# A decoder block in one kernel: constants in two loads, first norms ahead of the weights, first queries formed on chip, last expert's output in two halves

### Which function is being tuned?

```python
# 1: RWKV mixing
k_in = x * mix_k + prev_x * (1.0 - mix_k)              # the same for v_in and r_in
key, value = einsum('btc,dc->btd', k_in, wk), einsum('btc,dc->btd', v_in, wv)
wkv = _wkv_scan(key, value, time_decay, time_first)    # log-space scan along the tokens
y = einsum('btc,dc->btd', sigmoid(receptance) * wkv, wo)
# 2: cross attention, 16 heads of 8
scores = einsum('bhid,bhjd->bhij', x @ Wq, ctx @ Wk) * scale     # masked by the context's mask
y = (softmax(scores) @ (ctx @ Wv)) @ Wo
# 3: eight experts of 128 -> 512 -> 128, all of them run, weighted by a 1.5-entmax router
gates = entmax_bisect(xt @ Wr + br)
h = relu(einsum('td,edf->etf', xt, W1) + b1[:, None, :])
y = einsum('etd,te->td', einsum('etf,efd->etd', h, W2) + b2[:, None, :], gates)
```

### What does the change do?

- `pack` is loaded in two pieces: the first holds the identity, the five columns and the three mixing weights (517 of 981 columns), the second the rest. Steps wait for the piece that they read.
- VectorE forms the mixing weights after the first chunk's two norms, and TensorE waits for each of the three weights by itself.
- The mask is loaded and negated in the layout 16 partitions x 77 instead of 1 x 1232. The zeros for the three key slots go out in three DMAs, each behind the keys of the slot before, instead of one.
- The first chunk's queries no longer go through DRAM. ScalarE repeats `Wq`'s columns three times for each quarter (`wq3`), four matmuls write the queries to `bank_z` in the stacked arrangement, ScalarE copies 96 rows to `q_stack` in two operations, and VectorE subtracts on the 32 rows of the low part, in two.
- The last expert of the last group forms its output in two halves of 256 tokens in two banks (`bank_y` and `bank_s[1]`); copy, transposes, weighted additions and store follow for each half.
- All place numbers are drawn anew.

```diff
-for _name, _n in (("ident", P), ("vmask", NV * H), ("cols", 5), ("wkT", C), ("wvT", C),
-                  ("wrT", C), ("woT", C), ("Wq", C), ("Wo", C), ("Wr", E), ("b1", NS), ("b2", E)):
+for _name, _n in (("ident", P), ("cols", 5), ("wkT", C), ("wvT", C), ("wrT", C), ("vmask", NV * H),
+                  ("woT", C), ("Wq", C), ("Wo", C), ("Wr", E), ("b1", NS), ("b2", E)):
+HEAD = PACK["vmask"][0]
...
     "sync": {
-        "query": (15, 26, 42, 45, 51, 62, 69, 76),
-        "ask": (17, 27, 43, 46, 53, 63, 70, 79),
+        "query": (None, 25, 40, 43, 50, 59, 69, 76),
+        "ask": (None, 26, 41, 44, 51, 60, 70, 77),
...
     "tensor": {
-        "warm": (4, 12, 20, 24, 25, 26, 27, 30, 31, 32, 33, 34, 40, 42, 43, 48, 60, 61, 78, 82),
+        "warm": (1, 2, 9, 17, 26, 27, 29, 30, 31, 36, 37, 38, 42, 51, 59, 60, 61, 72, 78, 87),
-        "scores": (35, 36, 37, 41, 46, 47, 54, 55, 88, ...
+        "scores": (23, 25, 34, 39, 43, 46, 50, 56, 89, ...
-        "hidden": (80, 81, 85, 87, 91, ...
+        "hidden": (80, 81, 84, 86, 90, ...
...
     "vector": {
-        "query": (47, 99, 165, 204, 244, 315, 360, 402),
-        "peak": (67, 69, 71, 74, 77, 78, 83, 85, 119, ...
+        "query": (51, 98, 166, 206, 244, 315, 362, 400),
+        "peak": (52, 54, 70, 72, 75, 77, 80, 85, 120, ...
-        "turn2": (109, 111, 172, 173, 210, ...
+        "turn2": (108, 110, 171, 174, 210, ...
...
 sync:
-            sp.dma_start(pk[:, :], pack).then_inc(pack_in, 16)
+            sp.dma_start(pk[:, 0:HEAD], pack[:, 0:HEAD]).then_inc(pack_in, 16)
+            sp.dma_start(pk[:, HEAD:PACKED], pack[:, HEAD:PACKED]).then_inc(pack2_in, 16)
...
-            sp.dma_start(mask_u8[:, :], mask.broadcast_to([P, B * M])).then_inc(small_in, 16)
+            sp.dma_start(mask_u8[3 * HC:3 * HC + B, :], mask.rearrange("o (b m) -> (o b) m", m=M)).then_inc(small_in, 16)
...
-                    sp.dma_start(k_spill.rearrange("k (p n) -> p k n", p=P), zeros.rearrange("p (o n) -> p o n", o=1)
-                                 .broadcast_to([P, KEY_SPILLS, KEY_SLOT // P])).then_inc(zeros_out, 16)
+                    sp.dma_start(k_spill[0].rearrange("(p n) -> p n", p=P), zeros).then_inc(zeros_out, 16)
...
+                    if i + 1 < KEY_SPILLS:
+                        sp.dma_start(k_spill[i + 1].rearrange("(p n) -> p n", p=P), zeros).then_inc(zeros_out, 16)
...
+                    if g == G - 1:
+                        sp.wait_ge(last_done, 1)
+                        at = slice(START[g] + second_half[0], START[g] + SIZES[g])
+                        sp.dma_start(out[:, at, :], resid[:, at, :]).then_inc(stored, 16)
...
 scalar:
+            act.wait_ge(pack2_in, 16)
+            nc.scalar.activation(wq3[:, :, :, :], part("Wq").rearrange("p (r q o) -> p q o r", q=NQ, o=1)
+                                 .broadcast_to([P, NQ, 3, HC]), ACT.Copy).then_inc(wq_ready, 1)
...
+            def first_query():
+                for h in range(2):
+                    act.wait_ge(first_q, h + 1)
+                    nc.scalar.activation(q_stack[0:3 * HC, 0, 2 * h:2 * h + 2, :],
+                                         bank_z[h][0:3 * HC, 0:2 * NC].rearrange("r (q n) -> r q n", q=2), ACT.Copy)\
+                        .then_inc(first_hi, 1)
...
+                if i == E * G - 1:
+                    for h, part_of in enumerate(halves(g)):
+                        at = slice(part_of[0] * T, (part_of[-1] + 1) * T)
+                        act.wait_ge(y_full, i + 1 + h)
+                        nc.scalar.activation(yT[:, i % 2, at], last_banks[h][:, 0:len(part_of) * T], ACT.Identity,
+                                             bias=part("b2")[:, e:e + 1]).then_inc(y_ready, 1)
+                    return
...
 vector:
-                    ins = v.tensor_scalar(w_before[:, i, :], part(name), mix_c[:, i:i + 1], None, ALU.mult)
-                ins.then_inc(dve_const, 1)
+                    v.tensor_scalar(w_before[:, i, :], part(name), mix_c[:, i:i + 1], None, ALU.mult)\
+                        .then_inc(dve_const, 1)
...
-                v.tensor_scalar(masks, mask_u8[3 * HC:KS, :], -1.0, MASKED, ALU.add, ALU.mult).then_inc(mask_ready, 1)
+                v.tensor_scalar(masks, mask_u8[3 * HC:3 * HC + B, :], -1.0, MASKED, ALU.add, ALU.mult).then_inc(mask_ready, 1)
...
 (stats)
-                if (k, g) == (0, 0):
-                    weights()
 (norm)
+                if k == 0 and i == CHUNKS[0] - 1:
+                    weights()
...
+            def first_query():
+                for h in range(2):
+                    dve.wait_ge(first_hi, h + 1)
+                    lo = q_stack[2 * HC:3 * HC, 0, 2 * h:2 * h + 2, :]
+                    v.tensor_tensor(lo, bank_z[h][2 * HC:3 * HC, 0:2 * NC].rearrange("r (q n) -> r q n", q=2),
+                                    lo.bitcast(F32), ALU.subtract).then_inc(first_lo, 1)
...
+                if (g, e) == (G - 1, E - 1):
+                    moved(add(shared_bank(st), halves(g)[0]), st)
+                    dve.wait_ge(last_full, 1)
+                    add(bank_s[0], halves(g)[1]).then_inc(last_done, 1)
...
 tensor:
-            pe.wait_ge(dve_const, 1)
 (project)
+                if g == 0:
+                    pe.wait_ge(dve_const, i + 1)
...
+            def first_query():
+                pe.wait_ge(wq_ready, 1)
+                for q in range(NQ):
+                    ins = mm(bank_z[q // 2][0:3 * HC, q % 2 * NC:(q % 2 + 1) * NC],
+                             wq3[:, q, :, :].rearrange("p s r -> p (s r)"), xT2_2[:, 0, :], start=True, stop=True)
+                    if q % 2:
+                        ins.then_inc(first_q, 1)
...
 (down)
+                if n >= G * NS - FT:
+                    pe.wait_ge(scores_read, NQ * B)
+                    for bank, some in zip(last_banks, halves(g)):
+                        cut, to = slice(some[0] * T, (some[-1] + 1) * T), slice(0, len(some) * T)
+                        hi, lo = hid_hi[:, n % HIDS, cut], hid_lo[:, n % HIDS, cut]
+                        mm(bank[:, to], w2_lo[:, at], hi, start=(s % FT == 0), stop=False)
+                        mm(bank[:, to], w2_hi[:, at], hi, start=False, stop=False)
+                        ins = mm(bank[:, to], w2_hi[:, at], lo, start=False, stop=(s % FT == FT - 1))
...
 (gated)
+                if n == E * G - 1:
+                    fill_done(turn_y(shared_bank(st), halves(st[1])[0]), st)
+                    pe.wait_ge(y_ready, n + 2)
+                    turn_y(bank_s[0], halves(st[1])[1]).then_inc(last_full, 1)
```

More of the change, by code:

```diff
@@ L120 @@
     "sync": {
[L121 to L124, removed]
-        "query": (15, 26, 42, 45, 51, 62, 69, 76),
-        "ask": (17, 27, 43, 46, 53, 63, 70, 79),
-        "store": (77, 78, 82, 83, 84),
+        "load": (0, 3, 6, 9, 13, 14, 16, 17, 18, 22, 23, 31, 33, 34, 35, 38),
@@ L133 @@
[L133 to L137, removed]
[5 rows of a table removed]
+        "stats0": (0, 1, 2, 3, 7, 8, 17, 18),
+        "exponent": (None, 4, None, None, None, 10, None, None, None, 14, None, None, None, 22, None, None, None, 30,
+            None, None, None, 98, None, None, None, 125, None, None, None, 134, None, None),
@@ L143 @@
+        "denominator": (5, 13, 21, 29, 73, 110, 128, 148),
+        "split": (6, 9, 12, 15, 16, 19, 20, 24, 25, 26, 37, 44, 46, 51, 61, 72),
+        "stats1": (11, 23, 47, 71, 93, 124, 144, 156),
+        "stats2": (27, 28, 54, 55, 79, 88, 104, 107, 122, 139, 149, 153, 178, 187, 191, 195),
+        "hidden": (31, 32, 33, 34, 35, 36, 38, 39, 40, 42, 43, 45, 48, 49, 50, 52, 53, 56, 57, 58, 59, 60, 62, 63,
[5 rows of a table added]
             202, 203, 204, 205, 206, 208, 209, 210, 211, 212, 213, 214, 215, 216, 217, 218, 219, 220, 221, 222, 223,
@@ L154 @@
[L154 to L166, removed]
@@ L167 @@
-        "hidden": (76, 77, 81, 82, 84, 85, 88, 89, 98, 99, 106, 113, 118, 120, 126, 132, 134, 135, 136, 142, 144,
[5 rows of a table removed]
+        "turn0": (0, 8, 11, 25, 31, 41, 82, 339),
+        "key": (1, 14, 21, 36, 68, 232, 293, 346),
+        "value": (2, 10, 15, 38, 78, 265, 314, 358),
+        "exp": (3, 4, 5, 6, 18, 20, 26, 27, 30, 37, 39, 40, 61, 62, 72, 73, 79, 80, 124, 161, 255, 264, 266, 273,
+            327, 328, 330, 331, 354, 355, 373, 395),
+        "receptance": (7, 22, 23, 35, 70, 270, 301, 353),
@@ new lines @@
+        "keys": (9, 16, 17, 55, 75, 113, 122, 208, 226, 278, 281, 329, 362, 408, 416, 462),
+        "split": (12, 13, 19, 29, 32, 42, 44, 52, 54, 65, 69, 107, 112, 123, 141, 153),
+        "turn1": (24, 63, 131, 193, 245, 334, 388, 429),
+        "query": (28, 66, 136, 198, 249, 340, 392, 432),
+        "scores": (33, 34, 46, 47, 50, 51, 57, 58, 91, 93, 97, 98, 108, 109, 114, 116, 166, 167, 174, 175, 179, 180,
+            185, 187, 227, 228, 233, 234, 243, 247, 250, 252, 283, 286, 292, 296, 306, 307, 320, 321, 359, 368, 369,
+            370, 376, 378, 389, 393, 417, 420, 437, 442, 443, 444, 465, 466, 471, 472, 481, 490, 496, 497, 506, 507),
@@ new lines @@
```

(162 more changed lines are left out.)

95 lines of the change are left out of this document (30 added, 65 removed), and 64 rows, old and new, of the table PLACES.

### Where does the old version spend its time?

The page is one execution under the profiler, slowest core; times in us unless marked ns, Lnnn a source line. Parts: engine busy times, 40 slices in busy tenths (PEclk is TensorE's granted clock), DMA queues, the critical chain, the costliest instruction groups (busy, mean ns, idle before and its releaser), DMA issues.

```text
span 358.1 us, 7150 instructions
## 1 busy us (share of the span) xinstructions
PE 328.9 (92%) x2040; PEld 285.6 (80%) x2040; DVE 266.4 (74%) x766; ACT 283.4 (79%) x650; POOL 250.3 (70%) x296
## 2 busy tenths in 40 slices
PE   0776698998999999999999999999999999999994
PEld 0554596898889989998888889888888887888873
DVE  6999999999898887789679786797546425776213
ACT  1443486998999998898979987698798994999991
POOL 2576675867987664666887766777566583998892
PEclk9999999999999999999999999999999999999999
DMA  6637544406611231431026202231230000000000
GB/s 208 161 91 179 159 139 128 132 5 163 160 32 25 96 77 46 108 79 16 1 62 162 55 11 89 67 71 49 73 90 2 0 2 0 30 2 1 1 2 29
DMA packets 32937, 25.10 MB, mean 70 GB/s; under 512 B 23073, under 2 KB 27649, under 8 KB 32898
## 3 DMA queue, kind: packets, MB, share of 16 engines
q1 hardware_dynamic: 32898, 24.64, 25.9%
HBM read 18.22 MB, written 6.41 MB: 69 GB/s over the span
## 4 chain that ended last, share of the span: by engine, by line
PE 71%; DVE 17%; issue 4%; DMA 3%; POOL 2%; ACT 1%; SPq 1%; DVEq 0%; POOLq 0%
PE bank_z L1325 8%; PE bank_y L1340 8%; PE bank_y L1342 7%; PE bank_z L1327 7%; PE bank_y L1341 7%; PE bank_z L1326 7%; PE bank_o L1277 5%; PE bank_m L1260 4%; PE bank_m L1353 4%; PE bank_s L1251 2%; DVE xn_mix L920 2%; PE bank_o L1281 2%; PE bank_m L1204 1%; PE bank_m L1205 1%; DMA pk<-pack 1%
## 5 line engine op out<-in xcount | busy, mean ns | idle before, releaser
L619 POOL TENSOR_TENSOR hid_lo<-hid,hid_hi 128x512 fp32r<-128x512 f32 (+1 forms) x160 | 172.3, 1086 | 60.9 <-ACT hid L816 55.4
L812 ACT ACTIVATE hid_hi<-bank_z,pk 128x512 fp32r<-128x512 f32 (+1 forms) x160 | 96.8, 605 | 13.9 <-PE bank_z L1327 8.1
L816 ACT ACTIVATE hid<-bank_z,pk 128x512 f32<-128x512 f32 (+1 forms) x160 | 96.7, 604 | 0.3
L1340 PE MATMUL bank_y<-hid_hi,w_lo 128*128 128x512 f32 (+1 forms) x160 | 62.5, 390 | 0.0
L1325 PE MATMUL bank_z<-x_hi,w_lo 128*128 128x512 f32 (+1 forms) x160 | 61.7, 386 | 0.6 <-DVE x_lo L931 0.4
L1168 DVE SCALAR_TENSOR_TENSOR resid<-bank_m,gates,resid 128x128 f32<-128x128 f32 x128 | 36.5, 342 | 33.0 <-PE bank_m L1353 32.8
L1327 PE MATMUL bank_z<-x_hi,w_hi 128*128 128x512 f32 (+1 forms) x160 | 55.9, 349 | 0.0
L1341 PE MATMUL bank_y<-hid_hi,w_hi 128*128 128x512 f32 (+1 forms) x160 | 55.8, 349 | 0.0
L1342 PE MATMUL bank_y<-hid_lo,w_hi 128*128 128x512 f32 (+1 forms) x160 | 55.8, 349 | 0.0
L1326 PE MATMUL bank_z<-x_lo,w_hi 128*128 128x512 f32 (+1 forms) x160 | 55.8, 349 | 0.0
L1070 DVE TENSOR_REDUCE smax<-bank_s 128x4 f32<-128x308 f32 x64 | 29.7, 468 | 8.3 <-PE bank_s L1251 8.1
(11 more groups left out here) (125 smaller groups left out, 651.9 us busy)
## 6 DMA issues: line engine op xcount, KB each, us to landing
k_stack<-k_spill SPq DMA_DIRECT2D x16, 308.0 KB, 3.8
w_raw<-w SPq DMA_DIRECT2D x16, 256.0 KB, 3.0
q_stack<-q_spill SPq DMA_DIRECT2D x8, 384.0 KB, 3.3
k_stack<-k_spill SPq DMA_DIRECT2D x16, 154.0 KB, 3.8
q_spill<-q_parts SPq DMA_DIRECT2D x8, 256.0 KB, 2.1
k_spill<-k_parts SPq DMA_DIRECT2D x64, 19.2 KB, 1.8
resid<-x SPq DMA_DIRECT2D x8, 128.0 KB, 4.3
q_spill<-q_parts SPq DMA_DIRECT2D x8, 128.0 KB, 2.0
```

The source lines that it names most:

```text
L619: nc.gpsimd.tensor_tensor(hid_lo[:, i % HIDS, 0:n], hid[:, i % HS, 0:n], hid_hi[:, i % HIDS, 0:n].bitcast(F32), ALU.subtract).then_inc(hid ...
L812: nc.scalar.activation(hid_hi[:, i % HIDS, 0:n], z, ACT.Relu, bias=bias)
L816: nc.scalar.activation(hid[:, i % HS, 0:n], z, ACT.Relu, bias=bias).then_inc(hid_ready, 1)
L1340: mm(y, w2_lo[:, at], hi, start=(s % FT == 0), stop=False)
```

### How long did it take before?

| | |
|---|---|
| time, median of 3 runs | 359.47 us (358.74 to 359.59) |
| profiled execution, its own time | 359.92 us |
| its span | 358.1 us |
| granted TensorE clock, mean | 0.999 |
| PE busy | 328.9 us (92%) |
| PE weight loads busy | 285.6 us (80%) |
| ACT busy | 283.4 us (79%) |
| DVE busy | 266.4 us (74%) |
| POOL busy | 250.3 us (70%) |

### What happened to the run time?

The edit hardly moved the run time (-0.3%).

The changed kernel takes 357.85 us (median of 15 runs, 357.40 to 359.22) against 359.06 us before (15 runs, 357.99 to 360.14). The ratio is 0.997 (95% interval 0.9961 to 0.9979), which is 1.2 us less. The execution profiled after the change took 357.42 us with a span of 355.6 us. The one before took 359.92 us with a span of 358.1 us. So the two traces lie 2.5 us apart although the medians lie 1.2 us apart, and some of what a comparison of the two shows belongs to the spread between executions.

A forecast was written before the change was run, and what follows sets the result against it. TensorE was taken to bound 75 to 350 us and VectorE 8.2 to 42.2 us, so only the ends could gain. Start 1.2, first queries 0.8 and tail 1.0 us sum to 3.0 us, giving 356.4 us, range 354.0 to 358.8.

The forecast's parts named there:

- the new start: Kernel start, up to the first queries: norms, smaller first load and small mask, less added subtractions, together 1.2 us sooner.
- the first queries: First chunk's queries kept on chip instead of through DRAM: earlier scores fill gaps only, counted as 0.8 us saved.
- the tail: Kernel end after TensorE stops: with copy, transposes and gating halved, the last half takes 1.0 us less.
- the norms ahead of the weights: Start, VectorE: 0.5 us of work falls into its 1.52 us wait for the constants.
- the smaller load: Start: the smaller first load of constants lands sooner, estimated at 0.7 us.
- the small mask: Start: mask operation 77 elements wide instead of 1232 in one partition (0.80 us), saving 0.7 us.
- the queries' subtractions: First queries on VectorE: two operations of about 0.5 us replace one of 0.41 us, giving back 0.7 us at most.
- that work hardly changes: TensorE's work from 75 to 350 us, busy 271.56 of 275 us: the change can only act on the two ends.

### Why was the prediction wrong?

The direction was right. The size was not: 3.0 us were forecast (1.2 for the new start, 0.8 for the first queries, 1.0 for the tail) and 1.2 us came. **The measured gain is the halved tail**, the last expert's output in two halves. With this output made whole again, the changed kernel took 359.07 us against 358.91 us for the kernel before (ratio 1.0017, 1.0000 to 1.0034). The halved tail alone took 358.18 us (0.9984, 0.9968 to 1.0000), and in the traces it shortens the end by 1.1 us. **The step that failed is counting what start and first queries save, 2.0 us, as time saved at the end of the kernel: it came to nothing.**

The two ratios multiply to 1.0001 and not to the 0.997 that was measured on the whole change. That 0.3% is a little more than the intervals allow, and it stays unexplained.

- **The tail (1.0 us forecast): right.** The stretch from the last product to the end of the span went from 5.44 to 4.36 us, and to 4.32 us with the tail alone. The split matmuls cost nothing: from the start of the last hidden step to the last product it is 4.55 us whole and 4.57 us halved.
- **The start (forecast: 1.2 us for the norms ahead of the weights and the smaller load, 0.7 us for the small mask, less 0.7 us for the queries' subtractions): the term was mis-sized, and its mechanism was partly wrong.** The prediction let the first norms fill VectorE's wait for the constants. But the norms need `rstd`, which GpSimd has ready only at 5.2 us, so VectorE waits 1.20 us for that instead, and the weights, now behind the norms, start at 6.01 us. That the smaller load landed by 4.20 us is of little use behind this wait. `rstd` was ready at 5.21 us in the trace of before too, and the sum did not use it. The large load's landing was no fixed number either: in the old form VectorE's wait for the constants ended at 5.85 us in one execution and at 5.15 us in another. Against the former the new start, small mask included, puts VectorE 0.93 us ahead, against the latter 0.23 us. The small mask did what was forecast (0.20 us instead of 0.80).
- **What the prediction did not see in the start is TensorE's clock.** With tail and new start in the old order, TensorE starts 1.5 us sooner than with the tail alone while VectorE, which feeds it, is 0.23 us sooner, so TensorE stands idle for 2.83 us instead of 1.06 before the second chunk. The granted clock then fell to a mean of 0.57 from 17 to 20 us, pairs of projection matmuls took 1.06 us instead of 0.59, and VectorE waited 1.82 us for their result. That kernel took 359.28 us, ratio 1.0003. With five matmuls that nothing reads put into the idle stretch the clock stayed full in the trace, the wait was 0.25 us and the time 357.77 us, ratio 0.9946. Against the tail alone (0.9984) that is about 1.4 us, so the new start can pay a good part of the 1.9 us that norms, load and mask were forecast to bring; the two ran on different chips. The Trainium skill, in "TensorE: Matmul & The Clock Gate", section "HAM oscillation — how this bites in real kernels", warns that an idle TensorE between bursts of matmuls comes back at half rate. The trace without the five matmuls agrees, with 1.06 us a pair behind 2.83 us of idle time.
- **The first queries on chip (0.8 us forecast): no gain was seen.** The first scores start 8.65 us sooner (33.55 against 42.20 us), but VectorE was the bound there, so the time of the trip through DRAM was not on the path, while VectorE's two subtractions take 1.29 to 1.38 us instead of 0.41. In the old order, with the start and the tail, the queries on chip made the kernel slower (ratio 1.0052 against 1.0003). With matmuls that nothing reads put into TensorE's idle stretches the two took 0.9978 and 0.9946. So idle stretches and the clock behind them seem to have cost both kernels more than the queries did (the filled kernels ran on another chip), and between the two 0.3% of the 0.5% is left, with intervals that overlap. What the queries cost or give in the new order was not run apart.
- **The new order carries the change, and what it costs is only argued.** The whole change has the ratio 1.0052 in the old order and 0.997 in the new one. In the new order the fall of the clock does not reach VectorE: the clock was half in the changed kernel too, around 16 to 19 us, but its VectorE waited only 0.3 us for `k_sb`, the projected keys, and its first expert began at 60.57 us, no later than the 61.05 us of the execution without the halved tail, whose clock stayed full. On the other side stands the prediction's "that work hardly changes". TensorE's work in the middle is the same (281.14 us busy against 281.75), but its idle time was 4.96 us in the changed kernel and 3.98 us before. Three waits are longer in both traces of the new order: 1.3 us for the scores' bank, 1.1 us for `x_lo` (the low part of the experts' input) and 0.6 us for `hid` (the hidden values), against 0.5, 0.4 and 0.2 us; those for the residual are shorter. But the middles of the six traces in the old order lie anywhere from 283.30 to 286.37 us, partly by the wait for `k_stack` coming back from DRAM (0 to 1.7 us), and the 286.10 and 286.07 us of the new order are within that. So these waits are the order's, and that they are what took the start's gain is not shown.

One pair of traces adds up. With the tail alone, in an execution whose constants came early, the first expert began at 61.70 us, and in the changed kernel at 60.57 us (1.1 us gained); the middle took 285.03 and 286.10 us (1.1 us given back); the end is of equal length. The 2.5 us between the two traces of before and after would have suggested more; they came from a late execution before (359.92 us, median 359.06) and an early one after (357.42 us, median 357.85).

The sum of the forecast has a slip of 0.1 us: 359.47 less 3.0 is 356.5 and not 356.4.

One thing stays open: whether the new order's longer waits in the middle could be avoided without losing what it hides at the start. The old order with tail, new start and five filling matmuls, and with the queries through DRAM, has the ratio 0.9946 (0.9922 to 0.9971), against 0.997 (0.9961 to 0.9979) for the change as made. The intervals overlap, and the two were not run together, so that it is faster is likely but not shown.

### What carries over to other kernels?

Before a step is moved into another's wait, look up what the step itself waits for; here the norms only exchanged a wait for a load with one for `rstd`. Where one engine feeds another, starting the fed engine sooner than its feeder makes a longer hole. On TensorE such a hole can cost more than it saved, because the clock can fall behind it: look at the granted clock in the windows after every idle stretch that a change has lengthened, and at which engine waits for the matmuls that run there. A shorter way (8.65 us here) to an engine that is already full brings nothing but its own added work, while the work cut from the serial end behind the last product is the part that stayed in the measured time.

### What did the runs show of the hardware that I had not expected?

- An idle stretch of TensorE of 2.83 us, and one of 2.60 us in the changed kernel, was followed by half clock (1.2 instead of 2.4 GHz): 1.06 us for a pair of 256-wide matmuls instead of 0.59. With 1.06 us of idle time at the same place the clock stayed full. The length of the idle stretch alone does not decide: after 2.42 us there, with the same start and order as the changed kernel but a whole tail, the clock stayed full, and with the tail alone it fell behind 2.01 us at 29.9 us.
- Where the clock falls matters more than how often. With the tail alone the fall at 30 us left VectorE 0.66 us ahead of the kernel before at 40 us, where it had been 0.70 us ahead at 20 us. At 17 us, in the old order with the new start, a fall cost VectorE a wait of 1.82 us.
- How often the clock fell varied from run to run of one kernel. Where the order put matmuls on VectorE's path the time went with it: the whole change in the old order had a mean granted clock of 0.990 in its run of 358.81 us and 0.979 in its run of 363.89 us. In the changed kernel runs at 0.999 (357.85 us) and at 0.992 (357.40 us) hardly differ.
- Halving 512-wide matmuls to 256 cost nothing: twelve of them before and twenty-four after fill the same 4.6 us with the last hidden step, although each has a weight load of its own (0.19 us in the records).
